# A graph network on one core: mean passes with 64-wide tables in two column halves, and sums of weights taken in the build

### What does this kernel compute?

```python
x = layernorm(x + L0(x))   # two graph convolutions: relu(segsum(x[src]) @ W_rel + b + x @ W_root)
x = layernorm(x + L1(x))   # two mean passes, below
x = layernorm(x + L2(x))   # sums over neighbours with 1/sqrt(degree) weights
x = layernorm(x + L3(x))   # an edge MLP, summed by target and divided by the degree
# L1, twice:
h_q   = leaky_relu(h @ Qw.T + Qb)
msg   = h_q[src] * ppr_weight[:, None]
h_agg = segment_sum(msg, dst);  wsum = segment_sum(ppr_weight, dst)
h_agg = safediv(h_agg, wsum[:, None])          # divides by 1 where wsum is 0
h_new = leaky_relu(concat([h, h_agg]) @ Ww.T + Wb)
h     = safediv(h_new, norm(h_new))
```

### What was edited?

The node tables of the mean passes lose their column of ones and are 64 wide (`y64`). Even source blocks are multiplied into partitions 0 to 63 of the PSUM bank (the lower 64 columns of TensorE's array), odd ones into partitions 64 to 127 (the upper 64). `turn_sums` adds the two halves, since it multiplies by `two_idents`, two stacked identities of 64. ACT copies 128 partitions where it copied 65.

The sums of weights are no longer a product of the pass. In the build, `shape` adds up the weights of each target node with three DVE operations per chunk (`target`, and twice `weight_of` with an accumulated sum). SP stores them in `wsum_d` and loads them back with one node per partition, in the middle of the loads of the second convolution. Before MEAN1 DVE makes the reciprocals once, and `mean_norm` multiplies by them; three small operations per part go. The counts of `take_ranks` are kept in 2 bytes.

```diff
@@ shape
                 step(v.scalar_tensor_tensor(to[:, 1, :], s_blk, float(W), d_low, ALU.mult, ALU.add))
+                step(v.scalar_tensor_tensor(target[:, :], wrong[:, :], float(W), d_low, ALU.mult, ALU.add))
+                for d in range(W):
+                    v.scalar_tensor_tensor(weight_of[:, d, :], target[:, :], float(d), two[:, 2, :].bitcast(F32),
+                                           ALU.is_equal, ALU.mult, accum_out=wsums[:, c, d:d + 1])
@@ sync_dense
             for n in range(BLOCKS):
                 load(n)
+                if n == STREAMS - 1:
+                    with nc.allow_non_contiguous_dma(reason="a small table"):
+                        sp.dma_start(wsum_d.rearrange("(c w d) -> w c d", w=P, d=W), wsums[:, :, :])\
+                            .then_inc(wsum_kept, 16)
+                        sp.wait_ge(wsum_kept, 16)
+                        sp.dma_start(wsum[:, 0, :], wsum_d[0:LINE].rearrange("(b p) -> p b", p=P))\
+                            .then_inc(wsum_loaded, 16)
@@ ACT
-                nc.scalar.copy(sumsT[:, n % 2, 0:cols], bank(6 + n % 2)[0:ROW, 0:cols]).then_inc(mean_copied, 1)
+                nc.scalar.copy(sumsT[:, n % 2, 0:cols], bank(6 + n % 2)[:, 0:cols]).then_inc(mean_copied, 1)
@@ mean_norm
-                node(v.tensor_scalar(s0, wsum, 0.0, None, ALU.is_equal))
-                node(v.tensor_tensor(s0, s0, wsum, ALU.add))
-                node(v.reciprocal(s1, s0))
-                node(v.tensor_tensor(hv, sums_of[:, :, 0:D], wide_s1, ALU.mult))
+                by = wsum[:, 1, part[0] * PER_BANK:part[1] * PER_BANK].unsqueeze(2).to_broadcast([P, PER_BANK, D])
+                node(v.tensor_tensor(hv, sums_of[:, :, 0:D], by, ALU.mult))
@@ take_quad
-                    ins = v.tensor_copy(sums_d[:, (g * QUAD + t) % (2 * PER_BANK), :],
-                                        bank(6 + n % 2)[:, t * ACC:t * ACC + ROW])
+                    ins = v.tensor_copy(sums_d[:, (g * QUAD + t) % (2 * PER_BANK), 0:D],
+                                        bank(6 + n % 2)[:, t * D:(t + 1) * D])
@@ DVE, before MEAN1
-                    node(v.memset(y65(LAYER[p])[:, :, D:ROW], 1.0))
+                    dve.wait_ge(wsum_loaded, 16)
+                    node(v.tensor_scalar(wsum[:, 1, :], wsum[:, 0, :], 0.0, None, ALU.is_equal))
+                    node(v.tensor_tensor(wsum[:, 0, :], wsum[:, 0, :], wsum[:, 1, :], ALU.add))
+                    node(v.reciprocal(wsum[:, 1, :], wsum[:, 0, :]))
@@ turn_sums
-                    turn = mm(bank(6 + n % 2)[:, t * ACC:t * ACC + ROW], sumsT[:, n % 2, t * P:(t + 1) * P],
-                              ident[0:ROW, 0:ROW], start=True, stop=True)
+                    turn = mm(bank(6 + n % 2)[:, t * D:(t + 1) * D], sumsT[:, n % 2, t * P:(t + 1) * P],
+                              two_idents[:, :], start=True, stop=True)
@@ PE, the mean passes
-                    to = bank(6 + n % 2)[0:ROW, 0:cols * P].rearrange("p (t h n) -> p t h n", h=2, n=P // 2)
+                    to = bank(6 + n % 2)[:, 0:cols * P].rearrange("p (t h n) -> p t h n", h=2, n=P // 2)
...
                             s = j * PIECE + d
-                            last = mm(to, table[:, s, :],
-                                      wide_pieces[:, i % WIDE_SLOTS, 0:cols, :, d * P // 2:(d + 1) * P // 2], start=s == 0, stop=s == BLOCKS - 1)
+                            last = mm(to[s % 2 * D:(s % 2 + 1) * D], table[:, s, :],
+                                      wide_pieces[:, i % WIDE_SLOTS, 0:cols, :, d * P // 2:(d + 1) * P // 2],
+                                      start=s < 2, stop=s >= BLOCKS - 2, skip_group_check=True)
@@ tensors
-            own_count = sb("own_count", [P, BLOCKS, EG])
+            own_count = sb("own_count", [P, BLOCKS, EG], BF16)
```

More of the change, by code:

```diff
@@ L174, in build @@
         rows_d = dram("rows_d", [P * TILES, ROW])
+        wsum_d = dram("wsum_d", [WCH * P * W])
         a_d = dram("a_d", [BLOCKS, P, LINE], BF16)
@@ L209, in build @@
         dinv = sb("dinv", [P, BLOCKS])
+        wsums = sb("wsums", [P, WCH, W])
         stat = sb("stat", [P, 4, BLOCKS])
@@ L237, in build @@
             wrong = sb("wrong", [P, P])
+            target = sb("target", [P, P])
+            weight_of = sb("weight_of", [P, W, P])
             shape_w = sb("shape_w", [P, 2, 2, P])
@@ L256, in build @@
             sb = tensors_of(scope)
-            sumsT = sb("sumsT", [ROW, 2, BANK])
+            sumsT = sb("sumsT", [P, 2, BANK])
+            two_idents = sb("two_idents", [P, D])
+            wsum = sb("wsum", [P, 2, BLOCKS])
             h_d = sb("h_d", [P, 2, PER_BANK * D])
@@ L464, in build @@
             sem("tiles_marked"), sem("ranked"), sem("ranks_taken"), sem("places_made"))
+        wsum_kept, wsum_loaded = in_dst, in_edges
         CONV1, CONV2, MEAN1, MEAN2, TO_SRC, BY_SRC, EDGE = range(7)
@@ L1816, in x3 @@
             return tab[:, layer % 2, :].bitcast(BF16).rearrange("p (b f) -> p b f", f=X3)
-        def y65(layer):
-            return tab[:, layer % 2, 0:BLOCKS * ROW].rearrange("p (b f) -> p b f", f=ROW)
         def y64(layer):
@@ L2076, in table_chunk @@
                 else:
-                    v.tensor_copy(y65(layer)[:, b0:b0 + nb, 0:D], left)
+                    v.tensor_copy(y64(layer)[:, b0 * D:(b0 + nb) * D].rearrange("p (b f) -> p b f", b=nb), left)
                 if layer == 5:
@@ L2103, in mean_norm @@
             def mean_norm(n, part, sums_of, hf):
-                wsum = sums_of[:, :, D]
                 s0, s1, s2, s3 = (stat[:, k, part[0] * PER_BANK:part[1] * PER_BANK] for k in range(4))
@@ L2331, in vector_dense @@
             node(v.memset(deg[:, :], 0.0))
+            node(v.tensor_tensor(two_idents[:, :], ident[:, 0:D], ident[:, D:], ALU.add))
             node(v.memset(pads, PAD_LOW))
@@ L2339, in vector_dense @@
             dve.wait_ge(dense_out, CHUNKS * LAYER[CONV2])
-            node(v.memset(y65(LAYER[CONV2])[:, :, D:ROW], 1.0))
             for b in range(BLOCKS):
@@ L2540, in turn_sums @@
                 for t in range(quad_blocks(n % QUADS)):
-                    turn = mm(bank(6 + n % 2)[:, t * ACC:t * ACC + ROW], sumsT[:, n % 2, t * P:(t + 1) * P],
-                              ident[0:ROW, 0:ROW], start=True, stop=True)
+                    turn = mm(bank(6 + n % 2)[:, t * D:(t + 1) * D], sumsT[:, n % 2, t * P:(t + 1) * P],
+                              two_idents[:, :], start=True, stop=True)
                 turn.then_inc(mean_turned, 1)
             for p in (MEAN1, MEAN2):
-                table = y65(LAYER[p] - 1)
+                table = y64(LAYER[p] - 1).rearrange("p (b f) -> p b f", f=D)
                 pe.wait_ge(dense_out, CHUNKS * LAYER[p])
```

### What does the profiler show before the change?

The page is one execution under the profiler, slowest core; times in us unless marked ns, Lnnn a source line. Parts: engine busy times, 40 slices in busy tenths (PEclk is TensorE's granted clock), DMA queues, the critical chain, the costliest instruction groups (busy, mean ns, idle before and its releaser), DMA issues.

```text
span 5183.5 us, 91009 instructions
## 1 busy us (share of the span) xinstructions
PE 4221.2 (81%) x36043; PEld 2992.5 (58%) x36044; DVE 3002.9 (58%) x6033; ACT 1665.2 (32%) x5041; POOL 1856.9 (36%) x1803
## 2 busy tenths in 40 slices
PE   7888888888887988784887777497788888888888
PEld 6888888887774333232232332396566666666666
DVE  9999999996774223333233333244465556555556
ACT  5888888885884000000000000000121122221122
POOL 0000000000000036556455555301666666666664
PEclk9999999997898998886888888698788888888888
DMA  4777677775667865654676665495333333333333
GB/s 173 272 295 278 269 279 299 277 291 206 229 227 249 287 213 181 207 171 112 191 195 198 192 199 153 144 344 195 88 95 98 100 100 96 97 97 95 100 97 87
DMA packets 422293, 969.02 MB, mean 187 GB/s; under 512 B 70831, under 2 KB 347081, under 8 KB 396521
## 3 DMA queue, kind: packets, MB, share of 16 engines
q1 hardware_dynamic: 361993, 899.13, 50.6%
q0 software_dynamic: 59872, 64.00, 5.9%
HBM read 641.02 MB, written 321.93 MB: 186 GB/s over the span
## 4 chain that ended last, share of the span: by engine, by line
PE 36%; DVE 31%; another core or an unknown queue 18%; issue 7%; ACT 7%; DMA 0%; POOL 0%; DVEq 0%; ACTq 0%; SPq 0%; POOLq 0%
PE acc L2559 13%; DVE tab L620 10%; ACT stream L1990 5%; PE acc L2652 4%; DVE hot_s L616 4%; PE acc L2591 4%; DVE tab L614 3%; PE acc L2620 2%; PE acc L2663 2%; PE acc L2627 2%; PE acc L974 1%; PE acc L2638 1%; PE acc L2648 1%; DVE e_msg L2318 1%
## 5 line engine op out<-in xcount | busy, mean ns | idle before, releaser
L1958 POOL DMA_INDIRECT e_rows<-parts_d,e_gidx x980 | 969.2, 989 | 850.9 <-DMA parts_d<-tab 283.1
L2559 PE MATMUL acc<-stream,tab 128*65 128x512 f32 (+1 forms) x2548 | 1103.7, 588 | 5.1 <-issue 3.3
L1934 POOL DMA_INDIRECT recs_d<-recs,places_i x735 | 757.6, 1031 | 427.3 <-issue 220.5
L2559 PEld LDWEIGHTS acc<-stream,tab 128*65 128x65 f32 x2548 | 357.1, 143 | 663.5 <-issue 646.9
L872 PE MATMUL acc<-tab,hot_s 128*128 128x196 bf16 x3136 | 624.8, 251 | 55.6 <-DVE tab L620 33.1
L620 DVE TENSOR_TENSOR tab<-tab,nums 128x784 bf16<-128x784 bf16 x1176 | 592.1, 557 | 0.0
L874 PE MATMUL acc<-tab,hot_s 128*128 128x98 bf16 x3136 | 589.4, 211 | 2.4 <-issue 2.4
L875 PE MATMUL acc<-tab,hot_s 128*128 128x98 bf16 x3136 | 587.9, 210 | 2.3 <-issue 2.3
L2314 DVE SCALAR_TENSOR_TENSOR e_left<-acc,e_msg 128x448 f32<-128x448 f32 (+1 forms) x287 | 179.5, 626 | 619.7 <-ACT e_msg L2036 554.2
L2272 DVE TENSOR_TENSOR own_count<-in_block,acc 128x343 f32<-128x343 bf16 x105 | 53.7, 511 | 774.0 <-remote 425.0
L767 ACT CAST a_line<-acc 128x392 bf16<-128x392 f32 x784 | 453.3, 578 | 129.0 <-PE acc L875 115.3
(11 more groups left out here) (282 smaller groups left out, 7617.1 us busy)
## 6 DMA issues: line engine op xcount, KB each, us to landing
stream<-w_d SPq DMA_DIRECT2D x168, 1792.0 KB
w_d<-w_half SPq DMA_DIRECT2D x98, 1568.0 KB, 9.4
a_d<-a_line SPq DMA_DIRECT2D x49, 1568.0 KB, 5.8
stream<-a_d SPq DMA_DIRECT2D x49, 1568.0 KB, 6.9
stream<-at_d SPq DMA_DIRECT2D x84, 896.0 KB, 6.7
e_lowT<-recs_d SPq DMA_DIRECT2D x126, 448.0 KB
at_d<-at_runs SPq DMA_DIRECT2D x49, 896.0 KB, 4.1
at_d<-at_runs SPq DMA_DIRECT2D x49, 640.0 KB, 3.3
```

The lines of the kernel that those rows point to most:

```text
L1934: pool.indirect_dma_start(recs_d, bass.IndirectOffsetOnAxis(places_i[:, i % 2, t:t + 1], 0), recs[:, i * TPB + t, :], None, bounds_check=S ...
L1958: pool.indirect_dma_start(e_rows[:, i % GRING, t, :], None, parts_d, bass.IndirectOffsetOnAxis(e_gidx[:, i * EG + t:i * EG + t + 1], 0)).t ...
L2559: last = mm(to, table[:, s, :], wide_pieces[:, i % WIDE_SLOTS, 0:cols, :, d * P // 2:(d + 1) * P // 2], start=s == 0, stop=s == BLOCKS - 1)
```

### How fast was the old version?

| what | value |
|---|---|
| median of 3 runs | 5168.47 us (5167.23 to 5214.79) |
| profiled execution | 5185.39 us, of which the span is 5183.5 |
| PE busy | 4221.2 us (81%) |
| DVE busy | 3002.9 us (58%) |
| POOL busy | 1856.9 us (36%) |
| ACT busy | 1665.2 us (32%) |
| mean DMA rate | 187 GB/s over the span |
| TensorE's granted clock | 0.88 of full speed on average |

### What happened to the run time?

New time over old: 0.9691, so faster.

The changed kernel takes 5022.78 us (median of 4 runs, 5020.44 to 5030.51), the kernel before 5187.62 beside it: a ratio of 0.9691, 95% interval 0.9661 to 0.9721. The forecast was 4938 with a range from 4815 to 5105. The time is inside the range, but in the interval of the rival "hold by work" (5010 to 5110), not in the forecast's own (4880 to 5010). The profiled executions are 5183.5 (before) and 5018.5 us of span.

The account below looks back on a forecast made before the run. PE was taken to bound the first five quads, PE's late signals during scatter bursts the sorted ones. Terms 22 - 75 - 172 - 5 = -230 gave 4938 us against the median, range 4815 to 5105.

Parts of the forecast that it names:

- hold by work: Rival, sorted quads: PE's late signals begin after as much PE work as now; intervals 66 us, 5010 to 5110, chance 0.22.
- Halves overlap for 4-byte operands: Mean passes: matmuls into the two column halves run side by side, so 14 records take 3.0 us, not 6.0.
- no overlap: Rival, mean passes: 4-byte halves don't run side by side, PE stays where it was; 5185 us, chance 0.09.
- slower: Rival, mean passes: halves don't run side by side and weight loads are no longer hidden; 5340 us, chance 0.07.
- First five quads, -75: Start of the mean passes: DMA sets the pace in place of PE, ending near 1790 to 1800; -75 us.
- Build, +22: Build stage: three more DVE operations in each of 25 chunks, with nothing to hide them; +22 us.
- The sums' transfers, 0: Second convolution's loads: storing and reloading the weight sums on SP just fits into SP's wait there; 0 us.
- Sorted quads, -172: Mean passes from quad 5 on: 20 intervals between scatter bursts fall from 69 to 60 us on average; -172 us.
- half of the intervals come down to 54 and half only to 66: Sorted quads: the assumed split of interval lengths in us, giving 60 on average.
- the hold: Sorted quads: PE's signals arrive late in the second half of a 35-scatter burst; DVE's unnamed waits for ranks, 425.0 us.
- bursts some 60 us apart: Sign in the sorted quads of the profile after: POOL's groups of 35 scatters some 60 us apart, some back to back.
- waits with an unnamed releaser well under 425 us: Sign in the profile after: DVE's waits for ranks with no releaser named fall well under 425 us.

Follow-up runs that it names:

- one half only: The changed kernel with every source block multiplied into partitions 0 to 63: 5213.5 us, ratio 1.0066.
- one scatter: The changed kernel with one scatter of records per block in place of 35: 4526.23 us (one run).
- the paced one: The changed kernel with scatters in groups of 5, POOL waiting before each group for the group before the last to land: 4967.12 us, ratio 0.9575.
- The paced kernel before: The kernel before the change, with POOL waiting before each group of 5 scatters for the group before the last: 5109.53 us, ratio 0.9860.

### Why was the prediction right, and where its terms were off?

**Halves overlap for 4-byte operands:** right. 52 records in 12.18 us, and with one half only the gain is gone. The rivals "no overlap" and "slower" are out. A price of the changes between halves and full-width matmuls isn't seen. The argument that led there doesn't hold, though: four 2-byte matmuls to alternating halves in 0.64 us are 0.32 a pair, so by its own count two 4-byte records side by side in 0.43 us ask for half as much again in a time, not for no more. That they overlap was a guess that came true. And 112 records in 50.79 us are 0.45 each, not 0.43, since the stretch began at the lower clock; it changes nothing in the sum.

**First five quads, -75:** right, -70, and for the reason given: DMA at 381 GB/s sets the pace, and the clock stayed at 0.94 of full speed on average. PE was busy 152.73 of the 171.60 us, though, not about half as I had said: it is close behind.

**Build, +22:** right in the number: +17 in the profile, 22 us by ratio (9 to 36). The rows that bear it, lines 594 and 596 in the changed kernel:

```profile
L594 DVE SCALAR_TENSOR_TENSOR target<-wrong,bits x25: 291/291/295, 15.4 to 1160.0; 128x128 f32<-128x128 f32 x25
L596 DVE SCALAR_TENSOR_TENSOR weight_of<-target,fetch x50: 283/290/293, 15.8 to 1160.5; 128x128 f32<-128x128 f32 x50
L596 DVE DVE_READ_ACCUMULATOR weight_of<-target,fetch x50: 79/81/84, 16.0 to 1160.8; 128x1 f32 x50
```

The nearer row was line 584's, as chosen (0.29), but the accumulator is read on top of it, 50 times 0.08 us: 26 us of DVE in all, the upper part of my range. In the profile only 17 of them lengthen the build, so "nothing hides it" wasn't right either, and the two errors offset each other.

**The sums' transfers, 0:** right, with less room than I gave them. SP's timeline:

```profile
1242.38 0.44 SPq L1875 DMA_DIRECT2D wsum_d<-wsums  x1
1265.73 0.37 SPq L1878 DMA_DIRECT2D wsum<-wsum_d  x1
1275.70 9.56 SPq L1843 DMA_DIRECT2D stream<-a_d  x3
```

The wait for the store ends 23 us after its issue, and the fifth load goes out 10 us later.

**Sorted quads, -172:** the direction was right, the size was not; this is the term that was mis-sized. It measured -72 (20 x 3.6). The step that failed is "half of the intervals come down to 54 and half only to 66", and under it the fifth rank at 24 to 27 us after places, ahead of the hold: with one scatter PE does have it done at 25.9 us, but in the changed kernel the hold begins before that. The quads without a part did come down (56 to 63, from 58 to 65), but they had been the shorter ones already, so the mean of 69 that I started from was not theirs. The quads with a part went from 72 to 78 only to 69 to 74, since most of what stays behind the hold there are the part's steps, which a faster piece doesn't shorten. From the end of the hold to the places of such a quad, before and now:

```profile
2908.86 0.42 DVE L2068 TENSOR_TENSOR rest<-acc,dinv 128x256 f32<-128x256 f32 x1 [7.33 <-remote]
2926.80 0.18 DVE L2287 TENSOR_SCALAR places_i<-places 128x35 int32<-128x35 f32 x1
...
2786.20 0.42 DVE L2086 TENSOR_TENSOR rest<-acc,dinv 128x256 f32<-128x256 f32 x1 [19.26 <-remote]
2803.06 0.18 DVE L2302 TENSOR_SCALAR places_i<-places 128x35 int32<-128x35 f32 x1
```

That is 17.9 us before and 16.9 now. And the fifth rank isn't through before the hold in either kind: before, in quads without a part of the second pass, the third was the first to be held, now it is the fourth. That was the rival "hold by work". Its name says too much: the runs show that the hold comes with scatters issued without a pause. But with the same scatters it did begin sooner once PE was faster (a rank done 21.7 us after places is held, where one at 23.5 was not); why stays open.

**End of the second pass, -14:** not in my sum. The last quad and its parts come behind the last places; no run takes their shares apart.

**Second convolution, -22:** not from the change. Busy time in its first 46 us, in the changed kernel and in the paced one, which has the same program there:

```profile
1239.00:1285.00 46.00, 42.34 (x358) 37.84 (x357) 39.10 (x80) 27.77 (x154) 0.00 (x0) 0.93 0.72 215
```

```profile
1239.00:1285.00 46.00, 46.00 (x189) 39.01 (x188) 23.38 (x62) 9.65 (x31) 0.00 (x0) 0.50 0.53 153
```

One ran there at 0.93 of the full clock, the other at 1.2 GHz throughout (0.50). The profiled execution of the kernel before had the lower level for most of its first 63 us:

```profile
1222.00:1285.00 63.00, 60.23 (x322) 52.70 (x322) 37.26 (x79) 26.25 (x142) 0.00 (x0) 0.56 0.37 139
```

The start of the mean passes moves by some 18 us with it (1629 and 1647 in the two kernels above). The paced kernel before settles it: with the old program in this stage it took 389 us from the first load to the mean passes, as the changed kernel did, where the profiled execution of the kernel before took 411.

**What was luck.** The terms that I summed to -230 came to about -125 (17 - 70 - 72; the small ones weren't seen singly). The profiled difference of 165 us has 40 us that weren't in the sum, 22 of them the clock's, so part of the time's closeness to the forecast is chance; without them it would lie some 40 us higher, still inside the range. Of the signs that I had named, "bursts some 60 us apart" and "waits with an unnamed releaser well under 425 us" didn't come: the mean interval is 66.1 us, the value that I had given for a hold that moved along, and the waits rose to 481.9 us.

The sign of the change was rightly given a high chance, but the forecast's own 4880 to 5010 got 0.45 on the strength of one average, where quads with and without a part had to be priced apart.

### What carries over to other kernels?

Before pricing a faster engine, sort the loop's turns into kinds (here with and without a part) and ask of each what is still to be handed over when the engine is done; an average over kinds hides which one can gain. When signals of one engine arrive late, thin out the neighbour's work first: here a few waits on POOL told more, and brought more, than moving the ranks about. PE, made twice as fast in its largest group, handed the bound of the first five quads to the weights, and that could be named beforehand from the rate with a full queue.

### What was not expected of the hardware?

While POOL issued indirect DMAs one after another (0.97 us and 0.30 between), PE's semaphore updates came late, though PE went on with later matmuls. In the changed kernel the first rank that was late by over 2 us was one that PE had done 8 to 33 us after a burst's first scatter. The last late one was seen at most 53 us after it; the last scatter had been issued after 44 to 49 us. DVE's updates in the same time weren't late: in the burst above its signal of 2715.59 let PE begin at 2715.73. The list of waits of the changed kernel, 1800 to 3125 (us, times, longest), which answers to the earlier trace rows:

```profile
DVE own_count L2287 <- remote: 481.9, 32, 31.7
```

It needed neither the weights' stream nor the records' arrival in the table; with a pause of POOL after every seventh scatter it didn't occur. What in the chip holds the updates stays open: no run here separates the path of the updates from the issuing of the scatters.

A scatter of 16 partitions took POOL 0.845 us against 0.972 for 128.
